# A graph layer's normalising stage: VectorE empties the mixing tile's bank with the bias, GpSimd keeps only the root, maxima over partitions by TensorE

## What was changed

The maxima over the partitions are taken by a transpose on TensorE, a reduction on VectorE, a product of a diagonal with a matrix of ones, and a copy, in place of GpSimd's reduction over partitions. In the normalising stage the mean, the variance and the row bias are written by VectorE where they are kept; VectorE empties the mixing tile's bank, scales it and adds the bias in one instruction; GpSimd only takes the root. x has four buffers, moments are taken two tiles ahead, and the loops of the stage are unrolled. In the second convolution the mean is read from the new place.

```diff
-                pool.wait_ge(weights_max, 1)
-                pool.partition_all_reduce(sc[:, 0:8], wide[:], P, RMAX).then_inc(weights_all, 1)
 # TensorE, behind the transposes of the codes
+                pe.wait_ge(weights_max, 1)
+                pe.transpose(ps[0:8, 7, 0:P], wide[:], ident[:]).then_inc(weights_all, 1)
+                pe.wait_ge(weights_max, 2)
+                pe.matmul(ps[:, 7, P:P + 8], onesq[0:8], maxima[0:8], start=True, stop=True).then_inc(weights_all, 1)
 # VectorE
                 dve.wait_ge(weights_all, 1)
+                link(dve.tensor_reduce(largest_of[0:8], ps[0:8, 7, 0:P], AX.X, ALU.max))
+                dve.tensor_scalar(maxima[0:8], ident[0:8, 0:8], largest_of[0:8], None, ALU.mult).then_inc(weights_max, 1)
+                dve.wait_ge(weights_all, 2)
+                link(dve.tensor_copy(sc[:, 0:8], ps[:, 7, P:P + 8]))
...
 # GpSimd, normalising stage: keep() and add_bias() go
-                    pool.tensor_copy(xmean[:, one], aggr[:, b, 0:1])
-                    pool.tensor_copy(rowbias[:, one], xdot[:, b:b + 1]).then_inc(norm_kept, 1)
-                    pool.wait_ge(norm_ubuf, t + 3)
-                    pool.tensor_tensor(ubuf[:, b], ubuf[:, b], bvorow, ALU.add).then_inc(norm_added, 1)
+                for t in range(T):
                     pool.wait_ge(norm_var, t + 1)
+                    pool.tensor_tensor(xrstd[:, t:t + 1], veps[:, t % 2:t % 2 + 1], half[:, 0:1], ALU.pow
                                        ).then_inc(norm_rstd, 1)
...
 # VectorE, normalising stage
+                def normalise(t):
+                    b = t % 2
                     dve.wait_ge(norm_rstd, t + 1)
+                    if t >= 2:
+                        dve.wait_ge(norm_turned, t - 1)
+                    dve.tensor_scalar(xn[:, b], xin[t % XR], xaggr[:, t, 0:1], xrstd[:, t:t + 1],
                                       ALU.subtract, ALU.mult).then_inc(norm_xn, 1)
                     dve.wait_ge(norm_xn, t + 1)
                     dve.tensor_tensor_reduce(out=junk, in0=xn[:, b], in1=wqbkrow, scale=1.0, scalar=0.0,
+                                             op0=ALU.mult, op1=ALU.add, accum_out=rowbias[:, t:t + 1]
+                                             ).then_inc(norm_bias, 1)
+                    dve.wait_ge(norm_bias, t + 1)
...
+                def product(t):
+                    b = t % 2
+                    dve.wait_ge(norm_wvo, t + 1)
+                    if t >= 2:
+                        dve.wait_ge(norm_u[b], t // 2 * 16)
+                    dve.scalar_tensor_tensor(out=ubuf[:, b], in0=ps[:, 4 + b, :], scalar=c(F_U), in1=bvorow,
+                                             op0=ALU.mult, op1=ALU.add).then_inc(norm_ubuf, 1)
...
+                moments(0)
+                moments(1)
+                normalise(0)
+                for t in range(T):
+                    if t + 2 < T:
+                        moments(t + 2)
+                    if t + 1 < T:
+                        normalise(t + 1)
+                    low_parts(t)
+                    if t >= 1:
+                        product(t - 1)
+                product(T - 1)
                 low_part(dve, mparts, mraw, c(S_M))
...
 # ScalarE: the product's emptying goes
-                    act.wait_ge(norm_wvo, t + 1)
-                    act.wait_ge(norm_ufree, t + 1)
-                    act.activation(ubuf[:, b], ps[:, 4 + b, :], ACT.Copy, scale=c(F_U)).then_inc(norm_ubuf, 1)
+                for t in range(T):
+                    if t + XR < T:
+                        act.wait_ge(norm_xn, t + 1)
+                        act.dma_start(xin[t % XR], x_t[t + XR]).then_inc(norm_x[t % XR], 16)
+                    high_parts(t)
...
 # TensorE
+                turn(0)
+                for t in range(T):
+                    if t + 1 < T:
+                        turn(t + 1)
+                    multiply(t)
```

More of the change, by code:

```diff
@@ L33 @@
 I32 = mybir.dt.int32
-RMAX = bass.bass_isa.ReduceOp.max
-RADD = bass.bass_isa.ReduceOp.add
 P = 128
@@ L97, in split_weight @@
     link(low_part(dve, parts, raw, scale))
[L100 to L114, removed]
 def store_counts(sp, dram, tile, stored):
@@ L170, in gps_layer_kernel @@
         dinv = sb("dinv", [P, T])
-        xmean = sb("xmean", [P, T])
+        xaggr = sb("xaggr", [P, T, 2])
         xrstd = sb("xrstd", [P, T])
@@ L191, in gps_layer_kernel @@
         veps = sb("veps", [P, 2])
-        xdot = sb("xdot", [P, 2])
         mx = sb("mx", [P, 2, 8])
@@ L239, in gps_layer_kernel @@
         assert NB % 2 == 0 and QW * PW == NWIN
-        xin = z32(3072, 2 * D).rearrange("p (b n) -> p b n", b=2)
-        norm_x = [sem(f"norm_x_loaded{b}") for b in range(2)]
+        XR = 4
+        xin = [z32(at, D) for at in (3072, 3072 + D, 3072 + 4 * NE, 3072 + 4 * NE + D)]
+        norm_x = [sem(f"norm_x_loaded{b}") for b in range(XR)]
         oneblock = z32(5632, P)
@@ L255, in gps_layer_kernel @@
         onesq = regionB[:, 11264:11264 + P]
-        onerow = regionB[0:1, 11392:11392 + P]
+        largest_of = regionB[:, 11392:11393]
+        maxima = regionB[:, 11393:11401]
         BO, MEAN, SCALE, BIAS = range(4)
@@ L323, in _ @@
                 sp.wait_ge(prep_turned, NJ)
-                for b in range(2):
-                    sp.dma_start(xin[:, b], x_t[b]).then_inc(norm_x[b], 16)
+                for b in range(XR):
+                    sp.dma_start(xin[b], x_t[b]).then_inc(norm_x[b], 16)
             @block.gpsimd
@@ L577, in gps_layer_kernel @@
         norm_u = [sem(f"norm_mix_stored{b}") for b in range(2)]
-        norm_ufree = sem("norm_mix_buffers_free")
         norm_moments = sem("norm_moments")
@@ L582, in gps_layer_kernel @@
         norm_xn = sem("norm_xn_ready")
-        norm_bias = sem("norm_row_bias_done")
+        norm_bias = sem("norm_row_biases_done")
         norm_turned = sem("norm_xn_transposed")
@@ L588, in gps_layer_kernel @@
         norm_ubuf = sem("norm_mix_tile_scaled")
-        norm_added = sem("norm_mix_tile_ready")
-        norm_kept = sem("norm_mean_and_row_bias_kept")
         with nc.Block() as block:
@@ L594, in _ @@
             def _(sp):
-                store_tiles(sp, norm_added, 0, lambda t, b: sp.dma_start(
-                    mix_dram[bass.ds(t, 1)].rearrange("t p n -> (t p) n"), ubuf[:, b]), norm_u, norm_ufree)
+                for t in range(T):
+                    sp.wait_ge(norm_ubuf, t + 1)
+                    sp.dma_start(mix_dram[t], ubuf[:, t % 2]).then_inc(norm_u[t % 2], 16)
+                for b in range(2):
+                    sp.wait_ge(norm_u[b], 16 * T // 2)
             @block.gpsimd
@@ L599, in _ @@
             def _(pool):
-                def root(t, b):
+                for t in range(T):
                     pool.wait_ge(norm_var, t + 1)
-                    pool.tensor_tensor(xrstd[:, bass.ds(t, 1)], veps[:, b:b + 1], half[:, 0:1], ALU.pow
+                    pool.tensor_tensor(xrstd[:, t:t + 1], veps[:, t % 2:t % 2 + 1], half[:, 0:1], ALU.pow
                                        ).then_inc(norm_rstd, 1)
-                def keep(t, b):
-                    one = bass.ds(t, 1)
-                    pool.wait_ge(norm_bias, t + 1)
-                    pool.tensor_copy(xmean[:, one], aggr[:, b, 0:1])
-                    pool.tensor_copy(rowbias[:, one], xdot[:, b:b + 1]).then_inc(norm_kept, 1)
@@ L611, in add_bias @@
-                def add_bias(t, b):
-                    pool.wait_ge(norm_ubuf, t + 3)
-                    pool.tensor_tensor(ubuf[:, b], ubuf[:, b], bvorow, ALU.add).then_inc(norm_added, 1)
[L615 to L629, removed]
             @block.vector
             def _(dve):
[L633 to L639, removed]
+                def moments(t):
+                    b = t % 2
+                    dve.wait_ge(norm_x[t % XR], t // XR * 16 + 16)
+                    dve.bn_stats(stats[:, b], xin[t % XR]).then_inc(norm_moments, 1)
+                    dve.wait_ge(norm_moments, t * 2 + 1)
+                    dve.bn_aggr(xaggr[:, t], stats[:, b]).then_inc(norm_moments, 1)
@@ L640, in norm @@
                     dve.wait_ge(norm_moments, t * 2 + 2)
-                    dve.tensor_scalar(veps[:, b:b + 1], aggr[:, b, 1:2], EPS, None, ALU.add).then_inc(norm_var, 1)
-                def normalise(t, b):
+                    dve.tensor_scalar(veps[:, b:b + 1], xaggr[:, t, 1:2], EPS, None, ALU.add).then_inc(norm_var, 1)
+                def normalise(t):
+                    b = t % 2
                     dve.wait_ge(norm_rstd, t + 1)
-                    dve.wait_ge(norm_turned, t + 1)
-                    dve.tensor_scalar(xn[:, b], xin[:, b], aggr[:, b, 0:1], xrstd[:, bass.ds(t, 1)],
+                    if t >= 2:
+                        dve.wait_ge(norm_turned, t - 1)
+                    dve.tensor_scalar(xn[:, b], xin[t % XR], xaggr[:, t, 0:1], xrstd[:, t:t + 1],
@@ L651, in normalise, with low_parts @@
```

(49 more changed lines are left out.)

## The computation

```python
xn = _layernorm(x)                                   # x: (3750, 512), float32
x = x + gnn(xn, edges) + mix(xn)                     # two graph convolutions; an attention over all nodes
x = x + ffn(_layernorm(x))                           # fp8-like quantised product
...
def mix(xn):                                         # cut
    q, k, v = xn @ Wq + bq, xn @ Wk + bk, xn @ Wv + bv
    att = softmax(q @ k.T); att = att / (1e-9 + att.sum(axis=0))
    out = (v * att.sum(axis=1)[:, None]) @ Wo + bo
    out = (out - bn_mean) * rsqrt(bn_var + 1e-5) * bn_scale + bn_bias
    return relu(out) + xn
```

## The kernel as it stood

| what | value |
|---|---|
| time, median of 3 runs | 2003.94 us (2001.76 to 2004.1) |
| profiled execution: its own time, its span | 2004.21 us, 2002.5 us |
| busy share of the span: TensorE, VectorE, ScalarE, GpSimd | 93%, 67%, 41%, 32% |
| mean granted TensorE clock | 0.973 |
| first and last normalising instruction (VectorE, line 647) start | 87.46 us, 205.87 us |
| moments of two successive tiles (VectorE, line 637) start | 183.40 us, 187.49 us |
| first instruction of the next stage starts | 220.03 us |

### Profiler output for the unedited kernel

The page is one execution under the profiler, slowest core; times in us unless marked ns, Lnnn a source line. Parts: engine busy times, 40 slices in busy tenths (PEclk is TensorE's granted clock), DMA queues, the critical chain, the costliest instruction groups (busy, mean ns, idle before and its releaser), DMA issues. The chain is left out here.

```text
span 2002.5 us, 35770 instructions
## 1 busy us (share of the span) xinstructions
PE 1855.8 (93%) x11575; PEld 946.6 (47%) x11580; DVE 1346.3 (67%) x3620; ACT 820.2 (41%) x2166; POOL 632.5 (32%) x817
## 2 busy tenths in 40 slices
PE   7577799999999999997899999999998999999954
PEld 4333465555555655554344444444443444444422
DVE  5799689999999999998224333333332666666687
ACT  2322488888888888886220111111110000000046
POOL 3055455555555555562000000000000222222224
PEclk9699899999999999998999999999998999999989
DMA  7044111111111111111111211111211333333379
GB/s 242 25 128 129 35 41 49 52 41 41 41 41 42 41 57 45 41 41 40 40 43 61 77 59 59 59 59 63 75 59 61 114 117 120 116 114 116 117 204 122
DMA packets 57000, 151.41 MB, mean 76 GB/s; under 512 B 15808, under 2 KB 15936, under 8 KB 56880
## 3 DMA queue, kind: packets, MB, share of 16 engines
q1 hardware_dynamic: 39136, 116.96, 16.5%
q10 hardware_dynamic: 12672, 23.07, 3.8%
q0 software_dynamic: 5072, 9.87, 3.4%
HBM read 96.78 MB, written 53.10 MB: 75 GB/s over the span
## 5 line engine op out<-in xcount | busy, mean ns | idle before, releaser
L844 PE MATMUL ps<-regionA,regionZ 128*128 128x512 f16 (+1 forms) x2880 | 608.5, 361 | 2.4 <-DVE regionZ L1045 2.1
L969 POOL TENSOR_SCALAR regionB<-col,regionB 128x128 f16<-128x128 f16 x480 | 364.2, 770 | 261.8 <-PE ps L855 258.6
L844 PEld LDWEIGHTS ps<-regionA,regionZ 128*128 128x128 f16 x2880 | 257.6, 98 | 251.2 <-issue 1.7
L1404 PE MATMUL ps<-regionA,regionZ 128*128 128x512 f16 x1710 | 375.4, 380 | 0.0
L1404 PE MATMUL ps<-regionB,regionZ 128*128 128x512 f16 x1710 | 375.2, 380 | 0.0
L1404 PEld LDWEIGHTS ps<-regionA,regionZ 128*128 128x128 f16 x1710 | 167.5, 98 | 203.2 <-issue 2.2
L1404 PEld LDWEIGHTS ps<-regionB,regionZ 128*128 128x128 f16 x1710 | 167.6, 98 | 199.7 <-issue 1.9
L1024 DVE TENSOR_SCALAR regionB<-col,regionB 128x128 f16<-128x128 f16 x960 | 223.2, 273 | 0.0
L926 ACT CAST regionB<-ps 128x240 f16<-128x240 f32 x480 | 170.9, 356 | 103.0 <-PE ps L855 99.4
L1489 DVE SCALAR_TENSOR_TENSOR regionZ<-ps,f_z,rows 128x512 f32<-128x512 f32 x30 | 22.5, 751 | 280.1 <-PE ps L1405 280.1
L1021 DVE TENSOR_TENSOR regionB<-col,regionB 128x240 f16<-128x240 f16 x480 | 201.6, 420 | 0.3 <-issue 0.3
(11 more groups left out here) (245 smaller groups left out, 2042.2 us busy)
## 6 DMA issues: line engine op xcount, KB each, us to landing
regionZ<-counts_dram SPq DMA_DIRECT2D x60, 960.0 KB, 4.7
counts_dram<-regionB SPq DMA_DIRECT2D x30, 928.0 KB, 3.7
regionZ<-in_x ACTq DMA_DIRECT2D x58, 256.0 KB, 2.7
mix_dram<-regionZ SPq DMA_DIRECT2D x30, 256.0 KB, 2.0
regionZ<-mix_dram ACTq DMA_DIRECT2D x30, 256.0 KB, 2.9
out<-regionB SPq DMA_DIRECT2D x30, 256.0 KB, 3.1
out<-regionZ POOLq DMA_DIRECT2D x30, 256.0 KB, 4.9
regionA<-in_W SPq DMA_DIRECT2D x3, 1024.0 KB, 14.2
```

Of the source, the lines that this page charges most:

```text
L844: ins = pe.matmul(ps[:, 2 + g % SB, 0:n], gparts[:, b, l, k, :], xparts[:, r, k, a:a + n], start=(k == 0 and l == 0 and r == 0), stop=(k = ...
L969: ins = pool.tensor_scalar(lowhot[:, u % RING, q], col16[:, 0:P], column(low, t, u, q), None, ALU.is_equal)
L1404: pe.matmul(ps[:, b, :], cbuf[:, b, i, :], y[:, i, h, :], start=False, stop=False)
```

## Forecast, written ahead of the run

The prediction took VectorE's queue to pace the normalising stage, not TensorE. Savings of 5.5 us over 29 tiles, 3 at the head and 2 at the end sum to about 10.5 us: 1993.5 us, range 1988 to 2001.

## On the chip

Faster: a run takes 1.0% less time than it did.

The changed kernel takes 1982.91 us (1978.96 to 1983.72, 4 runs) against 2003.01 us (2001.76 to 2004.1, 4 runs): a ratio of 0.9896 with a 95% interval of 0.9879 to 0.9913, or 20.1 us less. 1993.5 us had been predicted, with 1988 as the lower end, so the gain is nearly twice the 10.5 us that were forecast.

What follows compares the result with a forecast made beforehand.

Steps and rivals of the forecast that it cites:

- collision: Normalising stage: VectorE's normalising instruction takes 1.36 us beside GpSimd's addition, 0.55 us without it; 0.81 us per tile saved.
- wait for GpSimd's root: Normalising stage, before VectorE's normalising instruction: 0.18 us of waiting per tile, counted as saved.
- new pass over the bank: Normalising stage: VectorE gets one more pass over a PSUM bank, adding 0.69 us per tile.
- Head: Start of the normalising stage: most of GpSimd's first-root stall goes with its reduction; first normalising instruction some 3 us earlier.
- tail: End of the normalising stage: adding the bias while emptying the bank saves about 2 us.
- What moving the bias is worth: Normalising stage, per tile: the collision's 0.81 us taken off, a pass over the bank of 0.69 us put in.
- the per-tile term: Normalising stage: each tile 0.2 us less, from 4.09 to about 3.9 us, or 5.5 us over 29 tiles.
- the new wait: Normalising stage, VectorE: waiting on the row bias adds about 0.1 us per tile.
- The strongest case against: Head and tiles: stall stays, maxima add 2 us, VectorE stays at 4.1 us per tile; about 2005 us; within 0.2%: 0.16.
- the maxima's 2 us: Head: taking the maxima by way of TensorE and back costs about 2 us more than the present 0.63 us wait.

## Review

### Why the prediction was right in direction and too small

The main cause of the measured 20.1 us is that VectorE's queue, which sets the pace of the normalising stage, went from 4.10 to 3.60 us per tile. That gave 15.5 us between the first and the last normalising instruction, in profiled executions 22.2 us apart. Most of it is a collision that went (0.82 us per tile) and a wait for GpSimd's root that went (0.27), against a new pass over the bank (0.66). Head (2.8 us) and tail (2.7 us) gave nearly all the rest.

**The collision: right.** The prediction said that VectorE's normalising instruction takes 1.36 us only because GpSimd's addition of 1.26 us runs beside it. With the addition alone taken away the instruction took 0.55 us and the kernel 1985.0 us instead of 2002.85. The Trainium skill, page "SBUF — State Buffer", section "Who interferes with whom", says that a VectorE instruction in a two-port mode and a GpSimd instruction exclude each other for the whole instruction, and that who issues first wins. This trace agrees on the order: normalising that starts 0.18 us after the addition ends 0.28 us after the addition's end, and in the changed kernel, where normalising starts first, it is GpSimd's root that grows from 0.55 to 0.80 us. The 0.28 us are less than the 0.55 us that normalising takes alone, so it does not wait with the whole of its shown time; in which mode it runs, no run here shows.

**What moving the bias is worth: right in its two terms.** The prediction took the collision's 0.81 us off and put an emptying of 0.69 us in, 0.12 us per tile. With the bias moved to VectorE in the old order, loops and buffers a tile took 3.93 us for 4.10, 0.17 less. That alone made the kernel 6.6 us faster (1995.98 us), part of it at the end of the stage. That the forecast for the whole change, about 3.9 us per tile, is close to these 3.93 us is chance: it also counted a wait that this kernel still has, and a new one that it lacks.

**The step that failed: the per-tile term, 0.2 us forecast, 0.50 us measured.** It was put together from the durations of the instructions that the bias touches, and the rest of the rewritten queue was taken as free. Set against the starts of VectorE's instructions, one tile before and one after, its terms come out so:

| from one start to the next on VectorE | before, us | after, us | less | the prediction |
|---|---|---|---|---|
| moments to aggregation | 0.83 | 0.72 | 0.11 | nothing |
| aggregation to variance | 0.21 | 0.21 | 0 | nothing |
| variance to what follows | 0.16 | 0.09 | 0.07 | nothing |
| low part to what follows (normalising, which waits for the root; after: the pass over the bank) | 0.88 | 0.61 | 0.27 | 0.18 |
| normalising to the dot product | 1.40 | 0.58 | 0.82 | 0.81 |
| dot product to what follows | 0.61 | 0.73 | -0.12 | about -0.1 |
| the pass over the bank to the next moments | none | 0.66 | -0.66 | -0.69 |
| tile | 4.09 | 3.60 | 0.49 | 0.2 |

So the collision, the pass and the new wait were priced rightly. What was missed is 0.18 us of queue that went and was put at nothing, and 0.09 us in the wait for the root, which was taken by its idle time. Three kernels measure the steps between 4.10 and 3.60 us: the bias alone gives 0.17 us, and two things lie between 3.93 and 3.60 us:

- The rewritten queues, 0.20 us per tile net, from the kernel with the bias alone moved to the changed kernel with the old order put back. The wait joined to the instruction behind it brings moments to aggregation from 0.83 to 0.72 us; putting just the separate wait back into the changed kernel made a tile 3.71 us for 3.60. The loop written out brings variance to the next instruction from 0.16 to 0.07 us. Low part to normalising falls from 0.86 to 0.74 us, as the root starts sooner behind its variance (0.23 us for 0.33); with VectorE's loop alone written out it did not, so this comes from GpSimd's side, where the loop was written out and the two copies went, and no run separates these. The new wait on the row bias gives 0.12 us back. The prediction counted this new wait and not what went.
- Moments two tiles ahead, 0.13 us per tile. With the old order put back into the changed kernel a tile took 3.73 us. The prediction had 0.18 us for the wait on the root in its sum, but as if moving the bias would remove it; with the bias moved alone it was still there (0.17 us of idle time). In the new order the root is ready in time, so the split between its sooner start (0.12) and the order (0.13) holds for this sequence of kernels only.

So 0.17 us (bias) + 0.20 (queues) + 0.13 (order) make up the 0.50. Over 29 tiles this is 14.5 us. The other 1.0 us of the stretch appears with the new order, which also starts the last normalising instruction earlier against the end of the stage: with the old order put back, the stretch was 29 times its 3.73 us (108.0 us), and the one behind it 10.06 us instead of 11.49.

**Neither the bias nor the queue does it alone.** The bias alone brought 6.6 us; the new order alone was not run. With VectorE's loop written out and its separate wait joined, but the addition kept, the kernel was only 1.8 us faster: the queue saved 0.20 us per tile, and normalising grew from 1.36 to 1.48 us, because it still could not end before the addition. With the addition taken away and no emptying put in its place, the tile stopped at 3.56 us, as the two buffers of x then ran dry every other tile (0.50 us of waiting). That the four buffers and the moments two tiles ahead belong together, as a tile two ahead needs its x earlier, is argued; no run took the four buffers away from the changed kernel.

**The head: right, by the cause that was named.** The prediction put most of GpSimd's late first root down to the reduction over partitions ahead of it and expected normalising 3 us earlier; it came 2.8 us earlier. With only the maxima moved the root followed its variance at once, where it had come 6.0 us behind it, and the kernel took 1998.52 us instead of 2002.85. The Trainium skill, page "GPSIMD Engine Reference", section "Instruction dispatch", gives about 6 us of code loading, invisible in the profile, for the first call of a freshly loaded GpSimd kernel. The 6.0 us between variance and root have that size, but here they fell on an ordinary root behind the reduction; the runs show that the stall goes with the reduction, not what it consists of.

**The tail: near in size, by luck in part.** 2 us were expected from adding the bias while emptying the bank, and 2.7 us measured. With the bias alone moved the stretch behind the last normalising instruction shrank by 4.1 us, and the new order gave 1.4 us of that back. Before, ScalarE's last emptying waited 2.48 us for a store to free its buffer, and the addition came behind it; after, the last pass waits only for TensorE's product. The low part of the score weights (2.34 us) did move behind the last tile, but the last pass over the bank ended 8.7 us after the last normalising instruction started, where the last addition had ended 11.5 us after it.

**The strongest case against did not come.** It had the stall staying, the maxima's 2 us on top and VectorE at 4.1 us per tile. The maxima did come later, by 2.9 us in the trace (0.9 us of that from ahead of them, so 2 us are theirs, as forecast), and were paid from the stall.

### What to carry to other kernels

When one engine's queue sets a stage, sum the distances between the starts of its instructions, not their busy times, and go through every wait, loop register and semaphore instruction that a rewrite adds or drops: here they and the new order were worth 0.33 us per tile, the work that was moved 0.17 us. Look for GpSimd instructions that lie over VectorE's, and price the collision by the same instruction where it runs alone. Then ask what the freed queue meets next, a wait for a result of another engine or a buffer, since the gain stops there.

### What the runs showed of the hardware that was not expected

- A VectorE instruction of 0.55 us that starts behind a GpSimd addition ends 0.28 us after it, whether it started 0.18 or 0.07 us after the addition's start (1.36 and 1.48 us). Starting earlier gained nothing.
- A wait with a semaphore addition as a separate instruction in VectorE's queue cost 0.11 us per use, though the profile counts no busy time for it.
- GpSimd's first root behind a reduction over partitions came 6.0 us after its operand was ready; without the reduction 0.24 us.
